# Two batches of a two-layer transformer block on one core: each batch in four banks of its own, its attention between the other's expert products, scores in fp32 on row groups

## The chip, the cores and the metric

The kernel runs on all 8 NeuronCores of one Trainium2 chip. Each core computes 2 of the 16 batches; the cores don't talk to each other. The metric is the device time of the slowest core in microseconds. The kernel before takes 129.46 us (median of three runs, 128.09 to 129.56).

## The reference

`x` is 16 batches of 128 tokens by 128 features. There are two layers, each an attention with residual and a mixture of experts with residual:

```
x = x + attention0(layernorm(x), ctx, ctx, tau, delta)     # 16 heads of 8 features
x = x + experts0(layernorm(x))    # 8 experts 128 -> 512 -> 128, relu, top 2, softmax over those two
x = x + attention1(layernorm(x), ctx, ctx, tau, delta)
x = x + experts1(layernorm(x))    # 8 experts, exact gelu, softmax over all, top 2, renormalised
scores = (q . k * tau[batch] + delta[batch, key]) / sqrt(8);  probs = softmax(scores)
```

Keys and values come from `ctx`, not from `x`, so they depend on no earlier layer. Only `x` (through q, the experts' input and the router) makes the chain. Both layers compute all 8 experts for all tokens; the router's weights (zero for the six unpicked) multiply the experts' outputs. Weights, inputs and outputs are fp32.

## The kernel before

Every tensor is stored with 128 partitions; a core holds both batches side by side (T = 256 tokens). TensorE walks one list, `PE_ORDER`, made of `ATTENTION_ORDER[layer]` (a written string) and `experts_order(layer)`. ScalarE, VectorE, GpSimd and the SyncE DMA queue have their own programs, and semaphores tie them together. Each engine works strictly in the order of its program.

The steps of an attention, for batch b, by the names used in the lists: `xT1` transposes the normalised x; `qp` projects it; `qs` (before) moves the queries into four units of 4 heads, each head in a band of 32 partitions of which 8 hold its features; `kp`, `ks` do the same for the keys. These moves are matmuls with 0/1 matrices (`sel`), and as they run in the rounded type fp32r, each operand is split into a high and a low part (`q_hi`, `q_lo`, `k_hi`, `k_lo`), L348 to L350 and L383, L384. Two further rows of each band carry the key's shift (`delta`) and minus the row's maximum, so that they are added by the matmul itself. `A` (L402) computes the scores of a unit with queries on the output's partitions, one matmul of 512 columns against `k_blocks`, in which the keys of the four heads stand block by block with zeros elsewhere; VectorE takes the maxima (L705). `mT` (L409, L413) turns the maxima and adds the queries. `B` (L424) computes the scores again, keys on the partitions, with the maxima in, 4 matmuls of 128 columns for each unit; ScalarE takes the exponential (L608). `PV` (L440) multiplies with the values, 32 output partitions for each matmul, four heads beside each other in column groups; a column of ones gives the denominators. `pT` (L449) turns the result, VectorE divides, `oT` (L455) turns it back, `wo` (L460) is the output projection. VectorE adds it to x (L728), takes mean and variance (L688 to L694), GpSimd the inverse deviation (L295), VectorE normalises (L698), `xT2` transposes.

The experts: `lg` are the router's logits, `H` (L497) the first product of an expert, 4 matmuls over both batches (256 columns), ScalarE applies relu or gelu (L639), `Y` (L509) is the second product, 4 matmuls of 128 columns for each batch, VectorE weighs it into x (L802). `gT` and `gb` add the experts' output bias. All four fp32 matmul kinds here show as two records each in the trace.

PSUM is 8 banks: four for units, two for PV, two that the small steps take in turn. In the expert stage three are for H and three for Y. `F:n` and `W:n` in `ATTENTION_ORDER` are fillers (L325): matmuls of 256 bf16 columns on a tile of zeros, `W` four at a time counted by one, whose results nobody reads. They stand where TensorE would wait. `F:30` stands at the start.

DMAs: SyncE's queue loads early_sb (x, identity, tau, biases), ctx_w_sb, sel_raw, late_sb, the first expert and attn_w_sb, then waits for the keys, spreads them into `k_blocks` with four DMAs, loads seven experts, and does the same again for layer 1. ScalarE's queue loads extra_sb, rows_sb (output biases, broadcast to all partitions) and b2_sb. An ACT_TABLE_LOAD loads ScalarE's table for the next function.

## Time and profile before

| | us |
|---|---|
| median of 3 runs (range) | 129.46 (128.09 to 129.56) |
| the profiled execution's own time | 129.12 |
| its span on the slowest core, core 7 | 127.3 |
| spans of the cores | 121.4 to 127.3 |
| TensorE busy | 115.8 |
| its fillers (L325), 154 records | 24.6 |
| first products H (L497), 128 records | 31.1 |
| second products Y (L509), 256 records | 30.8 |
| VectorE busy / ScalarE busy | 54.0 / 56.4 |

The time of an execution is a little longer than the span of its slowest core, as it includes what lies around the first and the last instruction. A group's busy time is the union of its records, so that overlapping records count once, while the mean of one record counts from its start to its result. Busy time of TensorE includes the fillers. All times below are us from the start of core 7's span.

### The profile page before, as it was taken

To read this page: it belongs to the slowest core of one execution; us is meant where nothing else is said; L and a number is where in the kernel's file an instruction comes from. 1 tells how busy PE (TensorE), PEld (TensorE's weight loads), DVE (VectorE), ACT (ScalarE), POOL (GpSimd) and SP (SyncE) were. 2 spreads that over 40 slices of the span, in tenths; PEclk is the share of its full clock that TensorE was granted. 3 is DMA by queue.
4 is the path that set the end of the run, shared out by engine and by line. 5 is a ranking of instruction groups with operands and counts; after the bars stand their busy time and mean duration, and the time that the engine had idled before them with its cause. 6 is when DMAs were issued, how large, how long until landed. Compare 5 with 4: busy or idle time off the path is not lost.

```text
span 127.3 us, 2295 instructions; the slowest of 8 cores (121.4 to 127.3 us)
## 1 busy us (share of the span) xinstructions
PE 115.8 (91%) x882; PEld 97.9 (77%) x882; DVE 54.0 (42%) x172; ACT 56.4 (44%) x131; POOL 11.4 (9%) x18
## 2 busy tenths in 40 slices
PE   6813699999999999999999999999899999999992
PEld 4611588898677889999999766888768978999991
DVE  6551866955261623311113529843534335111122
ACT  2103572376444841555550152557518435544420
POOL 8430000000021000000000300000112600000000
PEclk9996556999999999999999999999999999999999
DMA  4979136997002899950000000000000000000001
GB/s 100 108 69 342 41 68 152 309 407 309 1 0 53 137 264 413 418 207 0 0 0 5 0 0 0 0 5 0 0 0 5 0 0 3 0 0 5 0 0 41
DMA packets 5290, 11.02 MB, mean 87 GB/s; under 512 B 536, under 2 KB 2848, under 8 KB 5280
## 3 DMA queue, kind: packets, MB, share of 16 engines
q1 hardware_dynamic: 4976, 10.54, 26.1%
q10 hardware_dynamic: 304, 0.34, 3.2%
q8 instruction: 7, 0.11, 0.4%
q14 instruction: 3, 0.02, 0.1%
HBM read 9.96 MB, written 0.13 MB: 79 GB/s over the span
## 4 chain that ended last, share of the span: by engine, by line
PE 71%; DMA 8%; DVE 7%; issue 6%; POOLq 2%; ACT 1%; POOL 1%; SPq 1%; ACTq 0%; DVEq 0%
PE bank L509 21%; PE bank L497 18%; DMA sel_raw<-sel 8%; PE bank L325 6%; PE bank L424 6%; PE bank L440 3%; PE bank L402 3%; POOLq L113 2%; PE bank L449 2%; PE bank L383 1%; PE bank L413 1%; POOL rstd L295 1%; PE bank L384 1%; DVE neg_max L705 1%; PE bank L481 1%
## 5 line engine op out<-in xcount | busy, mean ns | idle before, releaser
L639 ACT ACTIVATE hidden<-bank,late_sb 128x256 f32<-128x256 f32 x64 | 28.2, 474 | 25.5 <-PE bank L497 25.4
L509 PEld LDWEIGHTS bank<-w_sb,hidden 128*128 128x128 f32 x256 | 30.6, 192 | 0.7
L497 PE MATMUL bank<-xt,w_sb 128*128 128x256 f32 x128 | 31.1, 385 | 0.0
L509 PE MATMUL bank<-w_sb,hidden 128*128 128x128 f32 x256 | 30.8, 275 | 0.0
L325 PE MATMUL bank<-warm 128*128 128x256 bf16 x154 | 24.6, 297 | 1.1 <-DVE warm L838 1.1
L497 PEld LDWEIGHTS bank<-xt,w_sb 128*128 128x128 f32 x128 | 22.2, 190 | 4.2 <-ACT xt L528 0.4
L802 DVE SCALAR_TENSOR_TENSOR early_sb<-bank,gates,early_sb 128x128 f32<-128x128 f32 x32 | 9.8, 346 | 29.1 <-PE bank L509 28.8
L325 PEld LDWEIGHTS bank<-warm 128*128 128x128 bf16 x154 | 15.8, 108 | 5.1 <-DVE warm L838 1.1
L295 POOL TENSOR_TENSOR rstd<-var_eps,minus_half 128x1 f32<-128x1 f32 x8 | 4.4, 559 | 84.4 <-DVE var_eps L694 84.4
L705 DVE TENSOR_REDUCE neg_max<-bank 128x4 f32<-128x512 f32 x16 | 10.2, 684 | 3.7 <-PE bank L402 3.5
L608 ACT ACTIVATE probs<-bank 128x512 f32<-128x512 f32 x16 | 8.7, 598 | 4.3 <-PE bank L424 4.3
L424 PE MATMUL bank<-q_max,k_blocks 128*128 128x128 f32 x64 | 8.8, 280 | 0.1
L424 PEld LDWEIGHTS bank<-q_max,k_blocks 128*128 128x128 f32 x64 | 7.8, 191 | 1.3 <-issue 0.8
L402 PE MATMUL bank<-k_blocks,q_tile 128*128 128x512 f32 x16 | 7.1, 492 | 0.0
L570 ACT ACTIVATE q_tile<-bank,late_sb 128x256 fp32r<-128x256 f32 x8 | 3.6, 474 | 3.3 <-PE bank L384 3.1
L440 PE MATMUL bank<-probs,v_sb 128*32 128x128 f32 x128 | 4.7, 277 | 0.0
L383 PE MATMUL bank<-q_hi,sel_q 128*128 128x256 f32 x8 | 3.0, 374 | 1.3 <-DVE q_lo L682 1.3
L536 ACT ACTIVATE xn<-bank,tau_sc 128x128 f32<-128x128 f32 x4 | 1.4, 365 | 5.8 <-PE bank L368 5.7
L583 ACT ACTIVATE sel_k<-sel_raw 128x256 fp32r<-128x256 f32 x1 | 0.4, 416 | 7.9 <-DMA sel_raw<-sel 7.9
L440 PEld LDWEIGHTS bank<-probs,v_sb 128*32 128x32 f32 x128 | 3.1, 109 | 0.6 <-ACT probs L608 0.3
L402 PEld LDWEIGHTS bank<-k_blocks,q_tile 128*128 128x128 f32 x16 | 3.2, 217 | 0.5 <-ACT q_tile L570 0.3
L336 PE MATMUL bank<-ctx_w_sb 128*128 128x256 f32 x2 | 0.7, 431 | 3.1 <-DMA ctx_w_sb<-ctx_w 3.1
(108 smaller groups left out, 105.6 us busy)
## 6 DMA issues: line engine op xcount, KB each, us to landing
w_sb<-experts SPq DMA_DIRECT2D x16, 512.0 KB, 8.3
k_blocks<-q_max SPq DMA_DIRECT2D x4, 128.0 KB, 3.0
attn_w_sb<-attn_w SPq DMA_DIRECT2D x1, 384.0 KB, 10.9
ctx_w_sb<-ctx_w SPq DMA_DIRECT2D x1, 257.0 KB, 7.8
sel_raw<-sel SPq DMA_DIRECT2D x1, 256.0 KB, 9.9
k_blocks<-q_max SPq DMA_DIRECT2D x4, 64.0 KB, 2.1
early_sb<-early SPq DMA_DIRECT2D x1, 195.0 KB, 4.7
extra_sb<-extra ACTq DMA_DIRECT2D x1, 193.0 KB, 4.9
```

Of the source, the lines that this page charges most:

```text
L295: pool.tensor_tensor(rstd[:, at], var_eps[:, at], minus_half[:, at], ALU.pow).then_inc(rstd_ready, 1)
L325: pe.matmul(bank[to][:, 0:T], warm[:, 0:P], warm[:, :], start=True, stop=True)
L383: pe.matmul(dst, sel_q[:, 0, j, :], q_hi[:, :], start=True, stop=False)
L402: pe.matmul(unit_bank[j][:, :], q_tile[:, j, tokens(b)], k_blocks[:, b, j, :, :].rearrange("p u t -> p (u t)"), start=True, stop=True).the ...
L424: last = pe.matmul(unit_bank[j][:, u * P:(u + 1) * P], k_blocks[:, b, j, u, :], q_max[:, b, j, :], start=True, stop=True)
L440: last = pe.matmul(pv_bank[b][quadrant(u), j * P:(j + 1) * P], v_sb[:, layer, b, HG * j + u, :], probs[:, b, j, u * P:(u + 1) * P], start= ...
L497: pe.matmul(h_bank[m % H_BANKS][:, 0:T], w_sb[:, layer, e, c * P:(c + 1) * P], xt2[:, :], start=True, stop=True).then_inc(h_full, 1)
L509: last = pe.matmul(y_half(layer, e, b), hidden[:, e % 2, c, tokens(b)], w_sb[:, layer, e, FF + c * P:FF + (c + 1) * P], start=c == 0, stop ...
L608: act.activation(probs[:, b, j, :], unit_bank[j][:, :], ACT.Exp).then_inc(b_free, 1)
L639: act.activation(hidden[:, e % 2, c, :], h_bank[(e * FC + c) % H_BANKS][:, 0:T], func, bias=late_sb[:, C_B1 + m:C_B1 + m + 1]).then_inc(hi ...
L705: dve.tensor_reduce(neg_max[:, b, j * HG:(j + 1) * HG], unit_bank[j][:, :].rearrange("p (u s) -> p u s", s=P), AX.X, ALU.max, negate=True) ...
L802: dve.scalar_tensor_tensor(out=X[:, b, :], in0=y_half(layer, e, b), scalar=gates[:, b, e:e + 1], in1=X[:, b, :], op0=ALU.mult, op1=ALU.add ...
```

## The change

- The PSUM banks are split by batch: batch 0 has banks 4 to 7, batch 1 banks 0 to 3. Within its four, a batch's steps take fixed banks (`banks_of`); semaphores count the uses of each bank.
- Every step is for one batch. `H` and `Y` come in halves of two matmuls of 128 columns (`H:layer,b,expert,half`), and four hidden tiles take turns. The router, the normalisation and the output bias are for one batch too.
- `ORDER` is one written list for TensorE, in which an attention of one batch stands between the expert products of the other: batch 1's of layer 0 among batch 0's products of layer 0, then layer 1's batch 0 among batch 1's products of layer 0, then layer 1's batch 1 among batch 0's products of layer 1. Layer 0's batch 0 stands alone at the start and batch 1's products of layer 1 alone at the end. The orders of ScalarE, VectorE and GpSimd are written out likewise.
- The scores are fp32. The weights of q and k are spread on the chip (`spread`) into bands of 32 columns, so that the projection puts each head into its band of 32 partitions at once. `A` and `B` are 16 matmuls each, on the 32 partitions of one head, the four heads of a unit in the four banks of the batch. The high and low parts, `sel`, `qs`, `ks`, `k_blocks` and its DMAs go. `mT` transposes the maxima only, and VectorE adds the queries (`queries_with_maxima`). `PV` takes one head of each of the four units.
- There are 15 fillers at the start and none after them.
- All experts' weights are issued at once behind attn_w_sb and late_sb. ctx_sb moves to ScalarE's queue, in front of a small shifts_sb and rows_sb.
- The attention's output bias is added to x one batch at a time, at the points written in VectorE's order.

The diff, cut to the orders and the steps that matter:

```diff
+ORDER = """
+fill:15,7,0 key0:0,0 key0:0,1 shift:0 xT1:0,0 key0:1,0 q:0,0,0 key0:1,1 q:0,0,1 xT1:0,1 q:0,1,0 A:0,0 q:0,1,1 value:0 key1:0
+key1:1 mT:0,0,0 mT:0,0,1 value:1 key1:2 B:0,0,0 B:0,0,1 key1:3 PV:0,0,0 PV:0,0,1 pT:0,0,0 PV:0,0,2 pT:0,0,1 PV:0,0,3 pT:0,0,2
+pT:0,0,3 A:0,1 oT:0,0 wo:0,0 xT2:0,0 lg:0,0 mT:0,1,0 mT:0,1,1 H:0,0,0,0 H:0,0,0,1 H:0,0,1,0 Y:0,0,0,0 H:0,0,1,1 Y:0,0,0,1
+B:0,1,0 B:0,1,1 H:0,0,2,0 H:0,0,2,1 PV:0,1,0 PV:0,1,1 pT:0,1,0 PV:0,1,2 pT:0,1,1 PV:0,1,3 pT:0,1,2 Y:0,0,1,0 pT:0,1,3 Y:0,0,1,1
+H:0,0,3,0 oT:0,1 H:0,0,3,1 wo:0,1 Y:0,0,2,0 H:0,0,4,0 H:0,0,4,1 Y:0,0,2,1 Y:0,0,3,0 xT2:0,1 H:0,0,5,0 lg:0,1 H:0,0,5,1 Y:0,0,3,1
+H:0,0,6,0 Y:0,0,4,0 H:0,0,6,1 Y:0,0,4,1 H:0,0,7,0 H:0,0,7,1 gT:0,0 H:0,1,0,0 gb:0,0 Y:0,0,5,0 Y:0,0,5,1 Y:0,0,6,0 Y:0,0,6,1
+Y:0,0,7,0 Y:0,0,7,1 H:0,1,0,1 H:0,1,1,0 Y:0,1,0,0 H:0,1,1,1 Y:0,1,0,1 xT1:1,0 H:0,1,2,0 q:1,0,0 q:1,0,1 H:0,1,2,1 Y:0,1,1,0
...
+H:1,0,3,0 Y:1,0,1,1 A:1,1 H:1,0,3,1 H:1,0,4,0 Y:1,0,2,0 Y:1,0,2,1 H:1,0,4,1 Y:1,0,3,0 mT:1,1,0 mT:1,1,1 Y:1,0,3,1 B:1,1,0
+B:1,1,1 gT:1,0 PV:1,1,0 PV:1,1,1 pT:1,1,0 PV:1,1,2 pT:1,1,1 PV:1,1,3 pT:1,1,2 pT:1,1,3 oT:1,1 H:1,0,5,0 wo:1,1 H:1,0,5,1
...
             sp.dma_start(early_sb[:, :], early).then_inc(in_early, 16)
-            sp.dma_start(ctx_w_sb[:, :], ctx_w).then_inc(in_ctx_w, 16)
-            sp.dma_start(sel_raw[:, :, :], sel).then_inc(in_sel, 16)
+            sp.dma_start(ident_sb[:, :], ident_q).then_inc(in_ident, 16)
+            sp.dma_start(attn_w_sb[:, :], attn_w).then_inc(in_attn_w, 16)
             sp.dma_start(late_sb[:, :], late).then_inc(in_late, 16)
-            sp.dma_start(w_sb[:, 0, 0, :], experts[0]).then_inc(in_expert[0][0], 16)
-            sp.dma_start(attn_w_sb[:, :], attn_w).then_inc(in_attn_w, 16)
...
+            for layer in range(LAYERS):
+                for e in range(EXPERTS):
+                    sp.dma_start(w_sb[:, layer, e, :], experts[layer * EXPERTS + e]).then_inc(in_expert[layer][e], 16)
...
+                    for j in range(UNITS):
+                        for u in range(HG):
+                            last = pe.matmul(bank[first_bank(b) + u][:, columns(j)], q_tile[quadrant(u), b, j, :],
+                                             k_tile[quadrant(u), layer, b, j, :], start=True, stop=True)
+                    last.then_inc(attn_full, 1)
                 elif kind == "mT":
+                    layer, b, half = piece[1:]
+                    for u in range(HG):
+                        pe.wait_ge(*read_out(("A", layer, b), first_bank(b) + u))
+                    for n in range(2):
+                        last = pe.transpose(bank_of(piece)[:, columns(n)], max_cols[:, b, 2 * half + n, :], ident)
+                    last.then_inc(attn_full, 1)
                 elif kind == "B":
...
+                    layer, b, half = piece[1:]
+                    pe.wait_ge(*read_out(("mT", layer, b, half)))
+                    for j in range(2 * half, 2 * half + 2):
+                        for u in range(HG):
+                            last = pe.matmul(bank[first_bank(b) + u][:, columns(j)], k_tile[quadrant(u), layer, b, j, :],
+                                             q_max[quadrant(u), b, j, :], start=True, stop=True)
+                    last.then_inc(attn_full, 1)
...
+                    for j in range(UNITS):
+                        last = pe.matmul(bank_of(piece)[quadrant(j), 0:P], v_sb[:, layer, b, HG * j + u, :],
+                                         probs[:, b, u, columns(j)], start=True, stop=True)
+                    last.then_inc(attn_full, 1)
...
+                elif kind == "H":
+                    layer, b, e, half = piece[1:]
+                    if e == 0:
+                        pe.wait_ge(*read_out(("xT2", layer, b)))
+                    if half == 0:
+                        pe.wait_ge(in_expert[layer][e], 16)
+                    for n in range(2):
+                        last = pe.matmul(bank_of(piece)[:, columns(n)], w_sb[:, layer, e, columns(2 * half + n)], xt2[:, b, :],
                                          start=True, stop=True)
...
+                    layer, b, e, half = piece[1:]
+                    pe.wait_ge(*read_out(("H", layer, b, e, half)))
+                    for c in range(2 * half, 2 * half + 2):
+                        last = pe.matmul(y_of(layer, b, e), hidden_of(layer, b, e)[:, c, :],
+                                         w_sb[:, layer, e, FF + c * P:FF + (c + 1) * P], start=c == 0, stop=c == FC - 1)
+                    if half:
+                        last.then_inc(y_full, 1)
...
-            act.dma_start(extra_sb[:, :], extra).then_inc(in_extra, 16)
+            act.dma_start(ctx_sb[:, :], ctx_w).then_inc(in_ctx, 16)
+            act.dma_start(shifts_sb[:, :], shifts).then_inc(in_shifts, 16)
             act.dma_start(rows_sb[:, :], rows.partition_broadcast(P)).then_inc(in_rows, 16)
             act.dma_start(b2_sb[:, :, :], b2.rearrange("e (a d) -> e a d", a=LAYERS)).then_inc(in_b2, 16)
...
+            def exponential(layer, b, u):
+                act.wait_ge(*full(("B", layer, b, 1)))
+                n = first_bank(b) + u
+                act.activation(probs[:, b, u, :], bank[n][:, :], ACT.Exp).then_inc(reading(("B", layer, b, 0), n), 1)
+            def heads(layer, b, u):
+                piece = ("PV", layer, b, u)
+                act.wait_ge(*full(piece))
+                act.activation(heads_t[:, b, u, :], bank_of(piece)[:, 0:P], ACT.Copy).then_inc(reading(piece), 1)
...
+            spread(0, "k"); spread(0, "q"); turned(0, 0); queries(0, 0); turned(0, 1); spread(1, "k"); spread(1, "q"); queries(0, 1)
+            values(0); keys(0); values(1); exponential(0, 0, 0); exponential(0, 0, 1); exponential(0, 0, 2); exponential(0, 0, 3)
+            keys(1); heads(0, 0, 3); stream(0, 0); router_exponential(0); hidden_units(0, 0, 0, 0); hidden_units(0, 0, 0, 1)
+            hidden_units(0, 0, 1, 0); hidden_units(0, 0, 1, 1); exponential(0, 1, 0); exponential(0, 1, 1); exponential(0, 1, 2)
+            exponential(0, 1, 3); hidden_units(0, 0, 2, 0); hidden_units(0, 0, 2, 1); heads(0, 1, 3); hidden_units(0, 0, 3, 0)
...
+            hidden_units(0, 1, 2, 1); hidden_units(0, 1, 3, 0); hidden_units(0, 1, 3, 1); hidden_units(0, 1, 4, 0)
+            hidden_units(0, 1, 4, 1); hidden_units(0, 1, 5, 0); exponential(1, 0, 0); exponential(1, 0, 1); exponential(1, 0, 2)
...
+            hidden_units(1, 0, 2, 1); queries(1, 1); hidden_units(1, 0, 3, 0); hidden_units(1, 0, 3, 1); load_table(ACT.Exp, 1)
+            exponential(1, 1, 0); exponential(1, 1, 1); exponential(1, 1, 2); exponential(1, 1, 3); load_table(ACT.Gelu, 2)
+            heads(1, 1, 3); hidden_units(1, 0, 4, 0); hidden_units(1, 0, 4, 1); hidden_units(1, 0, 5, 0); hidden_units(1, 0, 5, 1)
...
+                at = HROWS * u + ROW_MAX
+                dve.tensor_reduce(max_cols[:, b, :, at], bank[n][:, :].rearrange("p (j s) -> p j s", s=P), AX.X, ALU.max, negate=True)\
+                   .then_inc(reading(("A", layer, b), n), 1)
...
+            statistics(0, 0, 0); statistics(0, 0, 1); aggregate(0, 0, 0); aggregate(0, 0, 1); guard_variance(0, 0, 0)
+            guard_variance(0, 0, 1); query_biases(); normalise(0, 0, 0); add_attention_bias(0, 0); shift_rows(); keys(0, 0)
+            keys(0, 2); keys(0, 1); keys(0, 3); normalise(0, 0, 1); keys(1, 0); queries(0, 0); add_attention_bias(0, 1); keys(1, 1)
+            keys(1, 2); keys(1, 3); maximum(0, 0, 0); maximum(0, 0, 1); maximum(0, 0, 2); maximum(0, 0, 3); queries(0, 1)
+            queries_with_maxima(0, 0, 0); queries_with_maxima(0, 0, 1); heads(0, 0, 0); heads(0, 0, 1); heads(0, 0, 2)
+            denominators(0, 0); softmax_end(0, 0); turned_heads(0, 0); maximum(0, 1, 0); add_to_stream("wo", 0, 0)
+            statistics(0, 1, 0); aggregate(0, 1, 0); guard_variance(0, 1, 0); maximum(0, 1, 1); normalise(0, 1, 0); maximum(0, 1, 2)
+            maximum(0, 1, 3); router(0, 0, 0); router(1, 0, 0); router(2, 0, 0); router(3, 0, 0); router(4, 0, 0); router(5, 0, 0)
+            router(6, 0, 0); router(7, 0, 0); router(8, 0, 0); router(9, 0, 0); router(10, 0, 0); router(11, 0, 0); router(12, 0, 0)
...
```

The functions on the three engines named in these orders do for one batch or one head what the line of the same purpose did before: `heads` copies the PV result of one head of each unit, three on VectorE and the fourth on ScalarE; `keys(half)` on ScalarE copies half of layer 1's keys with two activations of 256 columns; `hidden_units` are two activations of 128 columns; `stream` copies the turned x; `statistics`, `aggregate`, `guard_variance`, `inverse_deviation` and `normalise` are the five steps of a normalisation.

## Rows read from the trace of the kernel before

**Rows 1.** The page, part 1: busy us (share of the span) and instructions.

```profile
PE 115.8 (91%) x882; PEld 97.9 (77%) x882; DVE 54.0 (42%) x172; ACT 56.4 (44%) x131; POOL 11.4 (9%) x18
```

**Rows 2.** The cores: span and mean granted TensorE clock.

```profile
core 6: 121.4 us, clock 1.000
core 7: 127.3 us, clock 0.960
```

**Rows 3.** Stages: length, busy us by engine, clock, DMA share, GB/s.

```profile
15.90:39.80 23.90, 23.65 (x203) 19.12 (x203) 13.93 (x39) 12.63 (x31) 1.13 (x2) 0.89 0.51 168
39.80:69.90 30.10, 30.10 (x205) 27.39 (x205) 8.23 (x31) 14.16 (x33) 0.00 (x0) 1.00 0.48 157
69.90:94.90 25.00, 23.79 (x222) 18.26 (x221) 13.88 (x41) 11.21 (x23) 2.19 (x4) 1.00 0.00 1
```

**Rows 4.** The fillers (L325) in one stage, the same columns.

```profile
69.90:94.90 25.00, 10.90 (x77) 1.00 0.00 1
```

**Rows 5.** Chain of waits: start, us, what; x counts merged records.

```profile
28.84 0.36 PE bank L440 x8
31.14 1.01 PE bank L440 x32
...
64.57 1.73 PE bank L497 x8
66.30 3.59 PE bank L509 x32
...
85.44 1.49 PE bank L424 x12
86.93 0.46 PE bank L449 x4
...
91.89 0.30 DVE early_sb L728
...
92.99 0.58 POOL rstd L295
...
125.01 0.35 DVE early_sb L802
```

**Rows 6.** Timeline, 12 to 15 us: start, busy us, engine, line.

```profile
12.24 0.61 ACT L536 ACTIVATE xn<-bank,tau_sc 128x128 f32<-128x128 f32 x2
...
13.87 0.31 PEld L348 LDWEIGHTS bank<-k_hi,sel_k 32*128 32x128 f32 x4 [0.23 <-issue]
13.87 0.60 PE L348 MATMUL bank<-k_hi,sel_k 32*128 32x256 f32 x4
...
14.47 0.44 PE L350 MATMUL bank<-extra_r,unit_r 32*128 32x256 f32 x4
```

**Rows 7.** DMA issues, KB and us to landing; core 6, then 7.

```profile
rows_sb<-rows ACTq DMA_DIRECT2D x1, 132.0 KB, 5.5
rows_sb<-rows ACTq DMA_DIRECT2D x1, 132.0 KB, 8.9
```

**Rows 8.** TensorE in short stretches, the columns of rows 3.

```profile
5.90:9.00 3.10, 0.01 (x1) 1.00 0.79 58
...
10.50:12.70 2.20, 0.01 (x1) 0.57 0.93 373
...
15.90:20.50 4.60, 4.57 (x19) 0.50 0.30 59
...
21.00:24.00 3.00, 3.00 (x24) 0.99 0.92 283
```

**Rows 9.** Groups by form: busy us, mean ns of one, idle before, releaser.

```profile
L802 DVE SCALAR_TENSOR_TENSOR early_sb<-bank,gates,early_sb 128x128 f32<-128x128 f32 x32 | 9.8, 346 | 29.1 <-PE bank L509 28.8 <-issue 0.2
L705 DVE TENSOR_REDUCE neg_max<-bank 128x4 f32<-128x512 f32 x16 | 10.2, 684 | 3.7 <-PE bank L402 3.5
L608 ACT ACTIVATE probs<-bank 128x512 f32<-128x512 f32 x16 | 8.7, 598 | 4.3 <-PE bank L424 4.3
...
L616 ACT ACT_TABLE_LOAD x1 | 1.3, 1283 | 0.0
```

More of the change, by code:

```diff
@@ new lines, in count_uses @@
+def count_uses():
+    uses, full, ended = {}, {}, [0] * 8
+    counts = {"attention": 0, "first": 0, "second": 0}
+    for piece in PE_ORDER:
+        if piece[0] == "fill":
+            uses[piece] = {piece[2]: ended[piece[2]]}
+            continue
+        uses[piece] = {}
+        for n in banks_of(piece):
+            uses[piece][n] = ended[n]
+            ended[n] += 1
+        group = {"H": "first", "Y": "second"}.get(piece[0], "attention")
+        if group != "second" or piece[4] == 1:
+            counts[group] += 1
+        full[piece] = counts[group]
+    return uses, full
@@ L112, in build, with turn_of @@
+USES, FULL = count_uses()
+def turn_of(layer, b, e):
+    return (layer * NB + b) * EXPERTS + e
+def build(nc, early, ctx_w, ident_q, shifts, rows, late, b2, attn_w, experts, out):
     stack = ExitStack()
@@ new lines, in keys @@
+            def keys(half):
+                act.wait_ge(*full(("key1", 2 * half + 1)))
+                if half == 0:
+                    act.wait_ge(in_early, 16)
+                for j in (2 * half, 2 * half + 1):
+                    at = E_BK + UNITS + j
+                    ins = act.activation(k_tile[:, 1, :, j, :], bank[1 + half][:, (j % 2) * T:(j % 2 + 1) * T]
+                                         .rearrange("p (b t) -> p b t", b=NB), ACT.Identity, bias=early_sb[:, at:at + 1])
+                ins.then_inc(reading(("key1", 2 * half)), 1)
@@ new lines, in keys @@
+            def keys(b, j):
+                piece = ("key0", b, j // 2)
+                if j % 2 == 0:
+                    dve.wait_ge(*full(piece))
+                if (b, j) == (0, 0):
+                    dve.wait_ge(*read_out(("shift", 0)))
+                ins = dve.scalar_tensor_tensor(out=k_tile[:, 0, b, j, :], in0=bank_of(piece)[:, columns(j % 2)],
+                                               scalar=early_sb[:, E_BK + j:E_BK + j + 1], in1=shift_tile[:, tokens(b)],
+                                               op0=ALU.add, op1=ALU.add)
+                if j % 2:
+                    ins.then_inc(reading(piece), 1)
```

1103 lines of the change are left out of this document (453 added, 650 removed), and 7 rows, old and new, of the table ATTENTION_ORDER.

## The prediction

> **What bounds the kernel now.** The page first: TensorE is busy 91% of the span, VectorE 42%, ScalarE 44% [rows 1]. The cores next: 121.4 to 127.3 us, and the shortest is the one whose TensorE clock never fell [rows 2]. I work on core 7, the longest. The stages show what the 91% hides [rows 3]: layer 0's attention runs to 39.8; its expert products fill 39.8 to 69.9 without a gap; layer 1's attention takes 25.0 us; then the last expert products. In those 25.0 us the fillers alone are busy 10.9 us [rows 4], and 1.2 us are idle: 12.1 of 25.0 us is time in which TensorE has nothing to do for either batch. The chain of waits gives the prices [rows 5]. An expert is 8 records of 256 columns in 1.73 us and 16 of 128 columns in about 1.79 us (an fp32 matmul is two records), so 3.52 us for both batches; sixteen are 56.3 us. Those must stay. What can go is the empty half of the attention.
>
> **Part by part.**
>
> *Expert products.* One batch at a time, all on 128 columns: per expert and batch 16 records at 3.59/32 = 0.112 us, for a half piece (4 records) 0.445 us. 128 half pieces are 57.0 us, 0.7 more than now.
>
> *Scores.* A is 4 matmuls of 512 columns before the change, B 16 of 128, 12 of them in 1.49 us, 2.0 us a batch [rows 5]. Both become 16 fp32 matmuls on 32 rows, 32 records. If four row groups run together, a batch's A or B is 8 times 0.112 = 0.9 us; if not, 3.56 us. No row shows fp32 in row groups; those are the bounds. The nearest rows: four key-spreading matmuls on 32 rows start together at 13.87, all four take 0.60 us with their four weight loads in 0.31 us, and the third of each set starts 0.6 us after the first, in four different banks [rows 6]; at 256 columns and half clock one alone streams for 0.21 us, so twelve in a row would need 2.56 us, and they took 1.04. That is full overlap, loads included, for the rounded type. For fp32 in column groups, PV: 32 records in 1.01 us and 8 in 0.36 [rows 5], 0.22 per four matmuls and 0.13 fixed. I take 0.9 us, plus 0.13 for each change of shape.
> The Trainium skill, "TensorE: Matmul & The Clock Gate", section on LDWEIGHTS, says that a load's time goes by its columns and not by its rows. By that alone the loads of A and B, all of 128 columns, would gain nothing from having 32 rows and the sum would be that of the serial rival below; the four loads in 0.31 us are what speaks for the overlap.
>
> *Rest of an attention*, per batch, an fp32 matmul of 128 columns at 0.22 and a transpose at 0.115 (four in 0.46) [rows 5]: q, 4 matmuls, 0.89; mT, 4 transposes, 0.46; PV in four pieces with pT between, 1.5, and 0.6 for changes; xT1, oT, wo, xT2, lg, gT, gb 1.15; A and B with their changes 2.1. Sum 6.7 us. After the first expert product there remain two full ones (layer 1), 4.2 us of batch 1 in layer 0, and 0.6 of batch 0: 18.2 us. Removed with them: high and low parts, qs and ks, k_blocks and its eight DMAs, all fillers but 15.
>
> *Until the first expert product* (now 39.8). VectorE's order puts the bias addition, which waits for rows_sb, ahead of the keys. rows_sb becomes third on ScalarE's queue; before the change it is second, issued at 1.2, and lands 8.9 us later on core 7, 5.5 on core 6 [rows 7]. In front of it 197 KB will stand in place of 193, and SP's queue moves 267 KB (early_sb, identity and Wq) first in place of 452 (early_sb, ctx_w_sb): I take 9.6 (bounds: core 6's 6.7, and 11, core 7's with 0.9 for the later issue). Then on VectorE shift rows, four keys, a normalisation, a key, two queries, each 0.26 to 0.4, the weighing on 128 columns being 0.35 [rows 9]: 13.1. Batch 1's q lies before A on TensorE, so A starts at 13.6; the clock is at half level by then, as now [rows 8], so A takes 1.8 and is read at 15.6. Four maxima of 0.65 to 0.68 [rows 9]: 18.3. TensorE in this time does value and two layer 1 keys, 4.3 us at half clock, so mT follows at 18.5; q_max 0.85, B: 21.3. Four exponentials of 0.60 [rows 9], 2.4 with the hand-over: 23.7. The fourth head copy stands on ScalarE behind keys(1), 0.9 more, then A of batch 1 (1.05) is in front of oT: 26.1. turned_heads, wo, and batch 1's first maximum in front of the addition: 27.8. From that addition to the transpose is 2.1 us in layer 1 now (91.89 to the end of the inverse deviation at 93.57, and 0.4) [rows 5]; two more maxima come before mT of batch 1, which is ahead of the first H: 31.8, with 0.4 of reserve for batch 1's queries at half clock. So 8.0 us earlier.
>
> *Waits between there and the end.* I walked the written order with 0.445 per half piece, 0.2 from a matmul's issue to its reader, 0.63 for two hidden activations (two on 128 columns took 0.61 [rows 6]). First pieces of a run: H of expert 1 needs the bank that hidden 0 is read from, 0.5 each time. Layer 0, batch 0's products with batch 1's attention: the fourth head copy stands behind four hidden activations, 0.5; oT follows two short pieces, 0.5; small ones 0.4: 1.9. Batch 1's products with layer 1's batch 0: mT waits for the maxima 0.3, the head copy behind hidden and a table load (1.28 [rows 9]) 0.4, the rest 0.6: 1.3. Layer 1's batch 0 with batch 1's attention: between B and oT no expert piece stands at all, while ScalarE does 4 exponentials, a table load and the copy: 4.1 us against 2.2 us of PV and pT, and 0.9 until oT; with the others 4.4. Last run 0.4 us. Sum 8 us, less 0.3 that overlaps: 7.7.
>
> *End.* From the last weighing at 125.0 to 127.3, 2.3 us, unchanged.
>
> *At nothing:* expert DMAs are issued without waits; all are on one queue, and 8 MB at the 157 to 168 GB/s of now [rows 3] are there by about 60 us against a first need of layer 1 at 74. VectorE, busy 42% [rows 1], gets twice as many small router steps; ScalarE 128 activations of 128 columns in place of 64 of 256: per half piece pair 0.63 of 0.89 us. If the cover goes, H waits for ScalarE.
>
> **Sum.** 31.8 + 57.0 + 18.2 + 7.7 + 2.3 = 117.0 us span, against 127.3. The profiled execution took 129.12, so 118.8; the median of the runs shown is 0.34 higher: **119.2 us**. The forecast's own range, waits at half to one and a quarter and rows_sb at its bounds, is 114.5 to 122.
>
> **Rivals.**
> 1. *The clock stays low* (0.27). Core 7 was idle from 5.9 to 9.0, its clock fell after 10.5 and came back only behind 4.6 us without a gap, 15.9 to 20.5, which the fillers made dense [rows 8]. After the change TensorE has about 40% work between 21 and 31.8. Then its parts of the chain there take 2.2 us more and the first 5 us of expert products run at 1.2 GHz, 2.4 lost: 123.8. Against: key1 and value make 13.6 to 18.5 dense, and the gaps are under 2.5 us.
> The Trainium skill, the same page, section "HAM oscillation", says that gaps between bursts send TensorE back to the half clock, which speaks against taking fillers out; by that rule alone the sum is this rival's.
> 2. *Waits twice as long* (0.13): each engine is in order, and one late weighing or head copy holds all that follows. 7.7 us more: 126.9. For it: now 12.1 us of one attention find no cover [rows 4]. Against: here 0.9 us of expert work stands at most joints.
> 3. *Row groups don't run together in fp32* (0.08), the slower side: 32 groups of four at 0.89 in place of 0.22, all on TensorE, 21.3 us: 140.5. It decides from a group of four taking 0.54 us: below, still no slower than now.
> 4. *Better* (0.10): rows_sb lands as on the quick cores and half of the waits vanish: 114.
> That row groups are not used at all cannot be: the operands are written by quadrant.
>
> **How the numbers follow.** The forecast has 0.42. Under 113.5 is 0.03 of rival 4; above 127.5 are rival 3 and 0.06 of rival 2: range 113.5 to 127.5. A measurement here tells about 2%, 126.9 to 132.0 being no change: faster 0.42 + 0.27 + 0.10 + 0.06 = 0.85, same 0.06, slower 0.09.
>
> **What would show it.** A's and B's 16 matmuls in about 1 us each at full clock (0.9 and two changes); the first expert product at 31.8 on the slowest core; VectorE's bias addition waiting for rows_sb until about 9.6; expert half pieces at 0.445 without loss; a hole of about 3 us before oT of layer 1's batch 1; PEclk at half from 10 to 18 and full after. It is wrong if the clock is low at 25 us, if the attention's steps slip behind ScalarE's hidden work, or if four row groups take over 0.3 us.

## The result and the profile after

The changed kernel takes **139.04 us** (median of five runs, 137.97 to 139.31) beside 129.31 of the kernel before: ratio 1.074, interval 1.066 to 1.083. It is slower by 9.7 us, where 119.2 and an upper end of 127.5 were forecast. The profiled execution took 138.08 us, 1.8 more than its span. Ratios throughout leave disturbed executions out while medians hold them, so the two can differ.

Part 1 of the page and the slices of the clock, of the slowest core:

```profile
PE 121.7 (89%) x1057; PEld 102.2 (75%) x1057; DVE 59.6 (44%) x209; ACT 62.4 (46%) x183; POOL 10.8 (8%) x19
PEclk9955555555555599999999999999999959999999
```

TensorE is 5.9 us longer busy than before [rows 1] although nearly all fillers are gone (24.6 us of records). The reason is in the second row: half clock from the third slice to the fourteenth, 7 to 48 us, and again at about 110. The cores (span, mean granted clock):

```profile
core 0: 126.9 us, clock 0.933
core 1: 128.6 us, clock 0.920
core 2: 132.6 us, clock 0.974
core 3: 132.4 us, clock 0.897
core 4: 136.3 us, clock 0.837
core 5: 128.6 us, clock 0.920
core 6: 129.1 us, clock 0.960
core 7: 136.1 us, clock 0.987
```

Cores 4 and 7 are equally long, at 0.84 and 0.99. Either the clock is not the cause or core 7's column is wrong, and the records decide. TensorE's timeline of core 7 (start, busy us, instruction, records), and a window of it (busy us of PE, PEld, DVE, ACT, POOL; granted clock; DMA share; GB/s):

```profile
1.06 3.38 PE L310 MATMUL bank<-warm 128*128 128x256 bf16 x15 [1.06 <-DVE warm L750]
5.17 2.08 PE L320 MATMUL bank<-ctx_sb,spread_sb 128*128 128x128 f32 x8 [0.72 <-ACT spread_sb L453]
...
15.44 2.09 PE L360 MATMUL bank<-k_tile,q_tile 32*128 32x128 f32 x32
22.00:26.00 4.00, 4.00 (x13) 2.84 (x14) 0.85 (x2) 0.96 (x3) 0.00 (x0) 1.00 0.99 321
```

A's 32 records (L360) take 2.09 us, as on core 4 at clock 0.50; at full clock they take 1.17. Before it, the fillers took 0.22 us each (0.11 at full clock) and the first keys (L320) 2.08, where core 4 needed 1.16 with a clock that had come up. So core 7 was at half clock from its first filler to 48 us, and its clock column shows none of this; on every core it shows 1.00 under these first fillers too. I therefore read the clock from durations of known groups. (The Trainium skill, "TensorE: Matmul & The Clock Gate", section "Seeing it yourself", warns that clock events in a trace can be unreliable; this trace agrees, 2.09 us under a column of 1.00.)

The chain of waits on core 4 up to the first expert product:

```profile
1.75 9.27 DMA rows_sb<-rows
...
11.04 0.29 DVE early_sb L605
11.34 0.34 DVE shift_tile L569
...
11.72 1.22 PE bank L320 x4
...
15.72 2.02 PE bank L360 x32
17.74 1.15 PE bank L349 x4
18.90 0.85 PE bank L336 x4
19.75 1.15 PE bank L329 x2
20.90 1.15 PE bank L330 x2
22.05 1.15 PE bank L329 x2
23.20 1.15 PE bank L330 x2
24.35 0.85 PE bank L368 x4
...
28.36 2.02 PE bank L375 x32
...
44.69 2.79 PE bank L421 x12
```

VectorE waits for rows_sb (L605, the output bias), and TensorE waits behind it for the shift tile (L569). Then the chain is TensorE alone: q of batch 1 (L349), value (L336), two pieces key1, each a shift product on 2 rows (L329) and a key product (L330), and the transposed maxima (L368). The first H (L421) is at 44.7; on the cores 35.4 to 44.5, before 33.8 to 39.8. Core 1's timeline shows the idle time ahead of key0:1,1, and core 4's windows that TensorE has none in 17 to 22 and 26 to 31 us:

```profile
12.16 1.22 PE L320 MATMUL bank<-ctx_sb,spread_sb 128*128 128x128 f32 x4 [3.72 <-DVE shift_tile L569]
```

```profile
17.00:22.00 5.00, 5.00 (x29) 3.25 (x25) 3.12 (x6) 0.38 (x1) 0.00 (x0) 0.50 0.98 349
26.00:31.00 5.00, 5.00 (x39) 3.19 (x38) 0.00 (x0) 0.94 (x3) 0.00 (x0) 0.50 1.01 338
```

The records also show what the clock was ahead of that wait. On cores 0, 1, 3 and 5 it was full by 6.6 us and fell in the wait. On core 4 it fell ahead of the wait, at about 7.2 us, and on cores 2, 6 and 7 it had not come up at all: 15 fillers stand at the start where 30 stood before the change. On all eight A took 2.09 us.

Later on core 4, layer 1 (chain of waits):

```profile
72.48 1.17 PE bank L360 x32
...
77.90 1.10 PE bank L375 x32
...
103.68 2.06 ACT probs L493 x4
...
105.77 0.86 ACT L526
...
107.17 0.27 ACT heads_t L498
107.44 0.04 issue
107.48 0.34 PE bank L390
```

At full clock A (L360) and B (L375) take 1.1 to 1.2 us. The last rows are the hole: exponentials, table load, the last head copy, then the last pT. TensorE is idle there for 0.50, 0.69 and 0.77 us, and the expert pieces behind it take 0.85 us in place of 0.45.

### The profile page after: what moved, and what is told of

It reads as the page before. It is cut to its first block, busy times and chain, and to the rows that moved or that the text cites. A ratio compares the mean times of both kernels' runs of the same rounds, so it can differ in the third digit from the quotient of the medians.

```text
span 136.3 us, 2824 instructions; the slowest of 8 cores (126.9 to 136.3 us)
## 1 busy us (share of the span) xinstructions
PE 121.7 (89%) x1057; PEld 102.2 (75%) x1057; DVE 59.6 (44%) x209; ACT 62.4 (46%) x183; POOL 10.8 (8%) x19
## 4 chain that ended last, share of the span: by engine, by line
PE 81%; DMA 7%; ACT 4%; DVE 3%; issue 2%; ACTq 1%; POOL 0%
PE bank L421 23%; PE bank L428 22%; DMA rows_sb<-rows 7%; PE bank L360 5%; PE bank L349 4%; PE bank L375 4%; PE bank L330 3%; PE bank L384 3%; PE bank L329 3%; PE bank L390 3%; PE bank L368 2%; PE bank L398 2%; ACT probs L493 2%; PE bank L343 1%; PE bank L336 1%
## 5 line engine op out<-in xcount | busy, mean ns | idle before, releaser
L517 ACT ACTIVATE hidden<-bank,late_sb 128x128 f32<-128x128 f32 x128 | 39.1, 367 | 29.1 <-PE bank L421 28.9
L421 PE MATMUL bank<-xt,w_sb 128*128 128x128 f32 x256 | 40.6, 291 | 0.5 <-ACT hidden L517 0.5
L428 PE MATMUL bank<-w_sb,hidden 128*128 128x128 f32 x256 | 38.2, 284 | 0.0
L421 PEld LDWEIGHTS bank<-xt,w_sb 128*128 128x128 f32 x256 | 35.3, 203 | 1.6 <-ACT hidden L517 1.1
L627 DVE TENSOR_REDUCE max_cols<-bank 128x4 f32<-128x512 f32 x16 | 10.1, 685 | 4.6 <-PE bank L360 4.6
L349 PE MATMUL bank<-xt,spread_sb 128*128 128x128 f32 x32 | 6.9, 366 | 0.4 <-ACT xt L460 0.4
L390 PE MATMUL bank<-ident_sb,heads_t 128*128 128x128 f32 x16 | 5.6, 352 | 1.4 <-ACT heads_t L498 0.7
L320 PE MATMUL bank<-ctx_sb,spread_sb 128*128 128x128 f32 x16 | 3.4, 360 | 3.8 <-DVE shift_tile L569 2.7
L360 PE MATMUL bank<-k_tile,q_tile 32*128 32x128 f32 x128 | 6.5, 359 | 0.3
L349 PEld LDWEIGHTS bank<-xt,spread_sb 128*128 128x128 f32 x32 | 5.7, 258 | 1.2 <-ACT xt L460 0.8
L360 PEld LDWEIGHTS bank<-k_tile,q_tile 32*128 32x128 f32 x128 | 5.6, 254 | 1.0 <-issue 1.0
L320 PEld LDWEIGHTS bank<-ctx_sb,spread_sb 128*128 128x128 f32 x16 | 2.8, 250 | 4.4 <-DVE shift_tile L569 3.0
L375 PE MATMUL bank<-q_max,k_tile 32*128 32x128 f32 x128 | 5.6, 321 | 0.2 <-DVE q_max L634 0.2
L375 PEld LDWEIGHTS bank<-q_max,k_tile 32*128 32x128 f32 x128 | 4.8, 220 | 1.3 <-issue 0.7
```

The source lines that it names most:

```text
L320: last = pe.matmul(bank_of(piece)[:, columns(n)], spread_unit(0, "k", 2 * half + n), ctx_t[:, tokens(b)], start=True, stop=True)
L349: last = pe.matmul(bank_of(piece)[:, columns(n)], spread_unit(layer, "q", 2 * half + n), xt[:, b, :], start=True, stop=True)
L360: last = pe.matmul(bank[first_bank(b) + u][:, columns(j)], q_tile[quadrant(u), b, j, :], k_tile[quadrant(u), layer, b, j, :], start=True, ...
L375: last = pe.matmul(bank[first_bank(b) + u][:, columns(j)], k_tile[quadrant(u), layer, b, j, :], q_max[quadrant(u), b, j, :], start=True, s ...
L390: pe.transpose(bank[first_bank(b)][:, columns(u)], heads_t[:, b, u, :], ident).then_inc(attn_full, 1)
L421: last = pe.matmul(bank_of(piece)[:, columns(n)], w_sb[:, layer, e, columns(2 * half + n)], xt2[:, b, :], start=True, stop=True)
```

## The experiments

Three theories stood after the result: (a) the clock: TensorE idle while VectorE waits for the bias, half clock after it; (b) the lateness of VectorE itself; (c) missing fillers as such. These edits are named below (orders shown in part):

```diff
 START, FIRST and HOLE: fillers
-fill:15,7,0 ... q:0,0,0 key0:1,1
+fill:30,7,0 ... q:0,0,0 fill:14,0,1 key0:1,1
-PV:0,0,2 ... PV:0,0,3 ... pT:0,0,3 A:0,1 oT:0,0 wo:0,0 xT2:0,0 lg:0,0 mT:0,1,0
+fill:2,0,2 PV:0,0,2 ... fill:2,0,3 PV:0,0,3 ... fill:4,0,4 pT:0,0,3 A:0,1 fill:2,7,5 oT:0,0
+fill:4,7,6 wo:0,0 fill:16,7,7 xT2:0,0 fill:2,5,8 lg:0,0 fill:8,5,9 mT:0,1,0
-pT:1,1,2 pT:1,1,3 oT:1,1
+pT:1,1,2 fill:9,1,10 pT:1,1,3 fill:6,1,11 oT:1,1
 BIAS: VectorE's order
-normalise(0, 0, 0); add_attention_bias(0, 0); shift_rows()
+normalise(0, 0, 0); shift_rows()
-queries(0, 0); add_attention_bias(0, 1); keys(1, 1)
+queries(0, 0); keys(1, 1)
-keys(1, 3); maximum(0, 0, 0)
+keys(1, 3); add_attention_bias(0, 0); add_attention_bias(0, 1); maximum(0, 0, 0)
```

### What the loss is made of

**START, FIRST and HOLE.** 

> The changed kernel with fillers put back where TensorE waits: 30 at the start, 14 while the keys wait for rows_sb, 34 in the sparse part of the first attention, 15 in the hole of layer 1's batch 1. Clock theory (the changed kernel loses because TensorE runs its first attention at half clock): the first expert product moves from 44.5 us on the slowest core to 33 to 36, the half-clock stretch at 109 us goes, and the time is 125 to 129 us. Order theory (it loses to the waits between engines written into the new orders, whatever the clock): fillers change less than 2 us, 137 to 141 us.

Measured: 135.2 us (128.3 to 136.5), between the two ranges. In the profiled execution two cores kept half clock for 23.9 us and had their first H at 45.3 and 45.7; the other six had it at 33.7 to 36.6. The 14 fillers took 1.7 us and left up to 2.6 us of the wait idle.

**BIAS.** 

> The changed kernel with VectorE's two additions of the attention bias moved behind the keys, so that shift rows and keys no longer wait for rows_sb (landing at about 11 us). No fillers added. Clock theory: A starts about 2.5 us earlier, but all of it at half clock, and a busier TensorE before 11 us may keep or lose the clock: 135 to 138 us. Rows theory (the wait for rows_sb is the main part of the miss): 128 to 132 us.

Measured: 126.63 us (126.2 to 129.7), ratio 0.978 (0.973 to 0.982), better than either range. Moving two VectorE instructions is worth 12.4 us by the medians. But some cores still lose the clock. Core 6, whose first H was at 36.5, lost it with no long gap (windows; the gaps before it were 0.33 and 0.51 us):

```profile
12.00:14.00 2.00, 1.49 (x7) 0.72 (x6) 2.00 (x6) 1.05 (x4) 0.00 (x0) 1.00 0.99 291
14.00:16.00 2.00, 2.00 (x5) 1.14 (x5) 1.27 (x4) 0.00 (x0) 0.00 (x0) 0.55 1.02 348
```

**All four edits.** 

> Both edits together: fillers back and the bias addition behind the keys. If the two costs are separate, the time is that of the fillers alone less 2 to 3 us: 122 to 127 us. If the fillers alone hide the wait for rows_sb, it equals the fillers alone within 1 us.

Measured: 124.15 us, ratio 0.959 (0.955 to 0.963), clock 1.00 on all cores, first H at 31.8 to 33.3.

**The kernel before, without any filler behind its first 30.** 

> The kernel before with all fillers behind the first 30 removed and nothing else changed. Clock theory: the clock falls in layer 1's attention, where fillers were 10.9 of 25.0 us, and stays low into the expert products; also between 10 and 40 us: 136 to 143 us, so that the changed kernel is to be compared with this one. Order theory: within 1% of the kernel before, 128 to 130.5 us.

Measured: 132.82 us, ratio 1.029 (1.023 to 1.035). The old order loses 3.6 us without its fillers (129.26 beside it), between the two ranges; its cores have a mean clock of 0.87 to 0.93 where those with the fillers have 0.96 to 1.00. (c) alone does not give 9.7.

**All fillers, with the idle time ahead of key0:1,1 wholly filled, bias as changed** (`fill:14,0,1` becomes `fill:36,0,1`). 

> The bias additions stay where the change put them, ahead of the keys on VectorE, so the keys are as late as in the changed kernel; but the fillers ahead of key0:1,1 are 36 (about 4 us, more than the longest wait there), so that TensorE never stands idle while VectorE waits for rows_sb. This separates two parts of the loss. Theory clock (the half clock after that idle stretch is the loss, the lateness of VectorE itself is small): every core keeps the full clock, first H at 34 to 35.5 us (the walk's 31.8 plus up to 3 us of late keys), time 126 to 127.5 us. Rival lateness (the late keys themselves are the loss, and moving the bias addition helped for that): first H stays at 40 us or later on the slowest core though the clock is full, time 131 us or more. Third: if the clock still falls on some cores with TensorE busy all the time, idling is not what lowers it, time 133 to 136 us as with the 14 fillers.

Measured: 126.63 us, ratio 0.982 (0.977 to 0.986), clock 1.00 on all cores, first H at 34.1 to 35.7. This separates the theories: with VectorE as late as in the changed kernel (L605 at 10.7 to 11.4 us, there at 10.6 to 11.6), the full clock gives 12.4 us back. The lateness itself (b) is at most the 2.5 us to the kernel with all four edits. A part of these is the block itself, which outlasts the wait: on core 0 VectorE's shift tile was done at 11.5, and key0:1,1 began at 13.7.

**The changed kernel with that one block of 36 fillers alone.** 

> The changed kernel with one addition: 36 fillers ahead of key0:1,1, so that TensorE is busy in the one place where it stood idle while VectorE waited for rows_sb; the start keeps its 15 fillers, and nothing else is added. Theory (that one idle stretch is what turned nearly all of the first part to half clock): most cores full from about 9 us on, first H at 33.5 to 36 us, 127 to 130 us; the waits of up to 2 us behind it cost at most a stretch of 3 to 7 us at half clock each. Rival (the clock falls at the later waits just as well, so fillers are needed all along the first attention): 133 us or more.

Measured: 130.76 us (128.2 to 135.6), ratio 1.000 (0.993 to 1.006). A took 1.17 us on all cores and the first H was at 33.2 to 36.7. A block of 4 us in the one wait gave back 8.3 us of the 9.7 by the medians, and all of it by the ratio. It does two things: where the clock was full it keeps it, and on cores 1, 3 and 4, where the work just ahead of it ran at half clock, it brings it back (4.9, 5.4 and 5.1 us for the block against 4.1 elsewhere). The clock fell again between 30 and 40 us and near 100.

### What keeps the clock low while TensorE is busy

In the changed kernel B took 1.17 us on cores 0, 1, 5 and 6, so the clock was back by 22 us there, and 2.09 on the other four. Each of these puts a block behind A:0,0, where the clock has already fallen.

**40 bf16 fillers** (`A:0,0 fill:40,0,1 q:0,1,1`). 

> The changed kernel with 40 fillers (bf16, 256 columns) right behind A:0,0, that is behind the place where the clock has already fallen, to ask whether it is the kind of work there (fp32 in small tiles, row groups, 2-row products) that leaves the clock low for 20 to 40 us though TensorE is busy all the time. At half clock 40 fillers take about 8.5 us, at full clock 4.3, of which the waits for the maxima hide about 2. Theory kind-of-work: the clock comes back during the fillers, on all cores by about 25 us; first H of the slowest core at 39 to 42 us in place of 44.5, time 133 to 137 us. Rival (what keeps it low is not the kind of work; it comes back at its own time, on some cores only at 48 us): the fillers only add: 143 us or more, first H at 50 us on the slowest core.

Measured: 135.01 us, ratio 1.045 (1.041 to 1.049). Forty added products made the changed kernel 4 us faster: the clock was full on all cores by 22 us, B took 1.17 on all, first H at 38.7 to 41.0.

**40 fp32 products of 128 rows** (the filler multiplies `ctx_t[:, 0:P]` with itself). 

> As the kernel with 40 bf16 fillers behind A:0,0, but the fillers are fp32 products (128 rows, 128 columns each, 0.11 us at full clock, as long as the bf16 ones with 256 columns). It asks which trait of the work brings the clock back. Theory dense-is-enough (40 products back to back on all rows of the array, whatever their type): the same as with bf16 fillers, clock back on all cores by 22 us, 134 to 136 us. Rival type (fp32 products do not bring it back; only bf16 does, and the attention's own fp32 products therefore leave it low as well): on several cores half clock to 30 us and beyond, 40 fillers at 0.21 us cost 8.5 us, 143 us or more.

Measured: 139.69 us. Neither total fits: an fp32 product is two records, so the block was twice as long as I had written. The clock was back on all cores by 21 us, so the type is not the trait.

**20 products of 2 rows** (the filler is the shift product). 

> As the kernel with 40 fp32 products of 128 rows behind A:0,0 (clock back on all cores by 21 us, the block 9.9 to 10.4 us long), but the block is 20 products of 2 rows by 256 columns, the form of the shift product that stands ahead of each key product of layer 1 (L329). Theory rows (products on few rows of the array do not bring the clock back, and the changed kernel's own block of shift products is why it stayed low): on several cores half clock through the block, which takes 12 us, B at 2.0 us, 141 us or more. Rival (a TensorE that is busy is enough, whatever the rows): full clock by 21 us on all cores, block 8 to 10 us, 137 to 139.5 us.

Measured: 156.67 us, ratio 1.217 (1.209 to 1.224). Core 4's timeline and window:

```profile
17.38 17.27 PE L311 MATMUL bank<-shifts_sb 2*128 2x256 f32 x40
17.00:35.00 18.00, 18.00 (x54) 13.75 (x51) 2.48 (x4) 0.00 (x0) 0.00 (x0) 0.50 0.98 337
```

TensorE counts as busy for 18.00 of 18 us and stays at half clock, on all eight cores: cores 0 and 7 have 1.00 in the column and the same 17.27 us. Theory rows holds; the block, expected at 12 us, was mis-sized.

**A:0,0 computed six times over.** 

> The same question for the other form that is new in the change: A:0,0 is computed six times over in place of once (192 products of 32 rows in row groups, four banks side by side; the result is the same). Theory groups (products in row groups do not bring the clock back): the six take 12 us at half clock on most cores and what follows stays at half clock, B at 2.0 us, 143 us or more. Rival: the clock comes back during them by 21 us, they take 8 to 9 us, B 1.1 us on all cores, 137 to 139.5 us.

Measured: 140.3 us (135.6 to 144.1, no ratio). The clock came back during the block on all cores, on core 4 by 15 us and on the others by 18 to 22 (from about 28 records in a microsecond to 44), so row groups are not what keeps it low. Core 0 shows something else (timeline, then windows):

```profile
23.92 0.95 PE L360 MATMUL bank<-k_tile,q_tile 32*128 32x128 f32 x24 [2.03 <-issue]
```

```profile
24.00:25.00 1.00, 1.00 (x25) 0.88 (x25) 0.07 (x1) 0.00 (x0) 0.00 (x0) 1.00 1.00 360
25.00:30.00 5.00, 5.00 (x15) 2.82 (x15) 3.05 (x6) 0.38 (x1) 0.00 (x0) 0.54 1.01 354
```

It fell again in value, at about 25.4 us, and stayed low through key1, the mix with the 2-row products, busy 5.00 of 5.00 us. Ahead of it TensorE stood idle from 21.9 to 23.9 us (all 192 records of A are in the trace), so this core does not tell whether the gap or the mix lowered the clock. The 192 products that the expectation speaks of are records: 96 matmuls, 80 of them added.

**The changed kernel, its shift products on 128 rows** (semaphore increments left out of the diff).

```diff
-        shifts_sb = sb("shifts_sb", [2, N_SHIFTS])
+        shifts_sb = sb("shifts_sb", [P, N_SHIFTS])
-            act.dma_start(shifts_sb[:, :], shifts)
+            act.wait_ge(shift_zeros, 1)
+            act.dma_start(shifts_sb[0:2, :], shifts)
+            dve.memset(shifts_sb[:, :], 0.0).then_inc(shift_zeros, 1)
             dve.memset(warm[:, :], 0.0)
```

> The changed kernel with its 15 fillers and its early bias additions, and one trait altered: shifts_sb has 128 partitions, zero below the first two, so that each shift product (L314, L329) runs on 128 rows in place of 2, in the same time and with the same result. TensorE still stands idle for the bias, so the clock still falls before A. Theory (the 2-row products between value and the keys of layer 1 are what leaves the clock low although TensorE is busy): the clock comes back on all cores by about 21 us, as it did on three cores of the changed kernel; A 2.0 us, but B 1.1 us everywhere, first H at 35 to 37 us, 130 to 133 us. Rival (those products are too few to matter, some cores come back only after 28 to 48 us as before): 138 to 139.5 us, first H of the slowest core at 44 us.

Measured: **129.96 us**, ratio to before 1.006 (1.002 to 1.009): 9.1 us below the changed kernel, with 15 fillers and the bias as early as there. TensorE on core 7 (timeline):

```profile
12.78 1.22 PE L321 MATMUL bank<-ctx_sb,spread_sb 128*128 128x128 f32 x4 [4.99 <-DVE shift_tile L571]
...
16.71 2.09 PE L361 MATMUL bank<-k_tile,q_tile 32*128 32x128 f32 x32
...
19.97 0.60 PE L330 MATMUL bank<-shifts_sb 128*128 128x256 f32 x2
20.40 0.59 PE L331 MATMUL bank<-ctx_sb,spread_sb 128*128 128x256 f32 x2
...
23.54 1.17 PE L376 MATMUL bank<-q_max,k_tile 32*128 32x128 f32 x32
```

The idle time is there (3.7 to 5.6 us on seven cores). On these the clock is low behind it (A 2.09), and it is back at 18 to 21 us: B took 1.17 on every core. First H at 34.7 to 36.4 there; on core 3, where the wait was only 1.0 us, A took 1.17 and the first H was at 30.3. This one profile does not tell what the padding did: on five of the seven cores the clock was back in q:0,1,1 or value, ahead of the first padded product of layer 1 (L330), and only on cores 4 and 5 in it. The spans of all executions tell it. In the changed kernel 16 of 40 core spans are above 132 us; here, in eleven executions, none of 88 is above 128.6. A second gain is in it: products of one shape follow each other in 0.44 us, those that alternate between 2 and 128 rows in 0.62 (full clock), so eight give up to 1.5 us. The rest, by subtraction 7.6 us or more, is the clock.

### What was reachable

**START and BIAS.** 

> The bias additions moved behind the keys, and 30 fillers at the start in place of 15; no other filler. Theory: what matters is that TensorE is busy from the start on and not idle for the bias; the later waits of 0.5 to 2 us do not cost the clock: clock 1.00 on nearly all cores, 124.2 to 125 us. Rival: the waits for the maxima and for the exponentials lower the clock too, as they did in the kernel with the moved addition and 15 fillers (126.6 us): 125.5 to 127 us, with half-clock stretches of 3 to 7 us on some cores.

Measured: 124.21 us, ratio 0.964 (0.959 to 0.970), in the theory's range, but with the clock at 0.97 on each core: it was lost once, behind the hole.

**START, FIRST and BIAS, no HOLE.** 

> As the kernel with the bias additions moved and all fillers, but without the 15 fillers in the hole of layer 1's batch 1. Theory: the hole there costs the clock, as the half-clock expert products behind it in the changed kernel did: 125.5 to 127 us (a stretch of 3.4 to 7 us at half clock is worth 1.7 to 3.4 us). Rival: without fillers the hole is too short to matter here, 123.5 to 124.3 us (0.3 us or so less, as no filler stands in front of the transposes).

Measured: 125.51 us, ratio 0.973 (0.968 to 0.979) against 0.959 with HOLE. Half clock behind the hole on four cores.

**START, BIAS and HOLE.** 

> The bias additions behind the keys, 30 fillers at the start, and the 15 fillers in the hole of layer 1's batch 1; no fillers in the first attention. With the two former alone (124.2 us) the clock was full but for 3.4 us behind that hole (four half pieces of the experts at 0.85 us in place of 0.45). Theory: the fillers in the hole keep the clock, 1.7 us less: 122.3 to 122.8 us. Rival: they stand in front of the transposes and cost what they save: 124 us.

Measured: 122.64 us, ratio 0.949 (0.946 to 0.952), as expected. Each core still lost the clock at 28 to 31 us, around the first H.

**START, FIRST, BIAS, and expert pieces in the hole.** ScalarE turns H:1,0,4 before the Exp table; `Y:1,0,3,1 Y:1,0,4,0` stand behind B:1,1, and `Y:1,0,4,1 H:1,0,5,0 H:1,0,5,1` ahead of pT:1,1,3. 

> As the kernel with the bias additions moved and fillers at the front, and in the hole of layer 1's batch 1 real work in place of the 15 fillers: H:1,0,4,1 is turned into hidden units before the Exp table is loaded, and Y:1,0,3,1, Y:1,0,4,0, Y:1,0,4,1, H:1,0,5,0 and H:1,0,5,1 stand behind B:1,1. Theory (TensorE is the bound everywhere behind the first H, so work that moves into a wait comes off the end): 1.64 us of fillers and some 0.6 us of waiting go, 122 to 122.8 us, the clock full. Rival (the chain of exponentials, table load and last heads on ScalarE sets the end of the hole; the two hidden units ahead of the Exp table make the exponentials late by about 0.5 us): 123.5 to 124.5 us, no gain.

Measured: 126.66 us, 2.5 slower than with fillers there; both theories missed. The chain of waits on core 4 behind wo (L398):

```profile
97.80 0.47 PE bank L398 x2
...
98.62 0.31 DVE stats L586
...
99.40 0.56 POOL rstd L280
...
99.98 0.36 DVE xn L598
```

The pieces had been the cover of the normalisation; taken from there, they left 2.2 us of waiting from 98.3, in which TensorE had only two half pieces and stood idle for 1.3 us. Behind it the clock fell on three cores. The hole was moved, not closed.

**START, BIAS, and the pieces shared between both waits** (`H:1,0,6,0 wo:1,1 Y:1,0,5,0 H:1,0,6,1 Y:1,0,5,1 gb:1,0 H:1,0,7,0 Y:1,0,6,0 H:1,0,7,1 xT2:1,1`, with ScalarE's and VectorE's orders to match). 

> The bias additions behind the keys, 30 fillers at the start, and expert work of batch 0 shared out over both waits of layer 1's batch 1: Y:1,0,4,0 ahead of PV:1,1,0, Y:1,0,4,1 and H:1,0,5,0 and H:1,0,5,1 ahead of pT:1,1,3 (the hole), and H:1,0,6,0 to H:1,0,7,1 with Y:1,0,5 and Y:1,0,6,0 ahead of xT2:1,1 (the wait for addition, statistics, deviation and normalisation behind the output product, which opened when too much was moved out of it into the hole). Theory: both waits are filled, about 2 us off the 124.2 us of the kernel without it, and the clock stays: 121.5 to 122.8 us. Rival: batch 0's remaining fifteen half pieces (6.7 us) are too few for both waits (some 4.5 and 4 us), or a VectorE or ScalarE step comes late: 123.5 to 125 us.

Measured: 122.96 us, ratio 0.950 (0.948 to 0.953), between the two ranges and the same as fillers in the hole.

**START, BIAS, HOLE and 18 fillers** (`wo:0,0 fill:18,7,7 xT2:0,0`). 

> Bias additions behind the keys, 30 fillers at the start, 15 in layer 1's hole, and 18 ahead of xT2:0,0, where TensorE waits some 2.7 us for addition, statistics, deviation and normalisation. Without these 18 (122.6 us) every core fell to half clock at 27 to 30 us for 3.4 to 6.8 us, over the first expert product (H:0,0 at 30.3 us, its first 12 products 2.79 us in place of 1.6). Theory: they keep the clock, 1.3 to 1.7 us less, 121 to 121.5 us. Rival: the 18 fillers outlast the wait, or the clock falls elsewhere: 122.3 us or more.

Measured: 121.50 us (121.41 to 121.61), ratio 0.941 (0.936 to 0.945); the clock full, first H at 29.3 to 30.7.

**The same with the shared pieces in place of HOLE.** 

> As the former, with expert work of batch 0 in the waits of layer 1's batch 1 in place of the 15 fillers. Theory: the same gain ahead of the first H, 121.3 to 121.8 us, as the two ways to fill the hole stood 0.3 us apart before. Rival: 122.7 us or more.

Measured: **121.39 us**, ratio 0.940 (0.936 to 0.944), 7.8 us below before and 17.6 below the changed kernel. Work or fillers, what counts there is that TensorE has something. Full-row shift products were not tried together with these.

## Why the prediction was wrong

The forecast's span was 117.0 and the measured one 136.3, 19.3 us more: 12.9 before the first H (44.7 in place of 31.8), 6.4 after it (91.6 in place of 85.2).

- *Row groups: right.* A and B in 1.1 to 1.2 us (1.0 forecast), where one after the other would be 3.56. Rival 3 is excluded, and half pieces took 0.45.
- *rows_sb: mis-sized.* 9.6 was taken with 11 as the bound. VectorE began at 10.6 to 11.6, and A at 15.3 to 16.2 in place of 13.6. What this costs is at most the 2.5 us between the two kernels at full clock.
- *From A to mT: the clock term was wrong.* I had A at half clock and let mT follow after 4.9 us. At full clock (the kernel with the wait filled) this stretch took 4.6 us, at half clock on core 4 8.6 us. My own 4.3 us for value and keys at half clock does not fit behind A's end at 15.4, and q:0,1,1 was not counted.
- *The return of the clock: the step that failed.* "key1 and value make 13.6 to 18.5 dense" was right, TensorE was busy without a gap, but the clock was back by 22 us on four cores only, and on core 4 at 48. I carried over from [rows 8] that work without gaps brings it back. There the work was fillers and products on 128 rows; here products on 2 rows stood in it. 20 such products alone kept it at half on all eight cores, and with all shift products on 128 rows no core stayed low (none of 88 spans above 128.6 us, where 16 of 40 were above 132). How many 2-row products it takes to keep it low is not shown. The other argument, "the gaps are under 2.5 us", missed too: the wait ahead of key0:1,1 was 2.7 to 3.7 us on six of eight cores.
- *Rival 1, the right mechanism, mis-priced.* It had 4.6 us, counting the chain behind 21 us and the first expert pieces. The changed kernel against the one with the wait filled shows 12.4 us: the whole first attention is TensorE's own chain, in which each step doubles. The Trainium skill, "TensorE: Matmul & The Clock Gate", section "HAM oscillation", says that an idle gap between bursts, when long enough, returns TensorE to half clock. This trace agrees for the fall on core 1 (3.7 us idle, then A in 2.09 us). On the two longest cores, 4 and 7, the work ahead of the wait was at half clock already. There the wait took nothing away, but filled with a block the clock was full behind it on all eight; and on all of them the size came from what followed. That 15 fillers at the start might be too few was in no rival. Putting back the 30 and nothing else was not tried.
- *Waits: 7.7 us, measured about 11.6.* In the kernel with all four edits, at full clock, it is 86.8 us from the first H to the end of the last Y, where the forecast's terms (57.0, 18.2 and 7.7) make 82.9: 3.9 more, not rival 2's doubling. On core 4 of the changed kernel it is 89.5; the other 2.7 us fit half clock around the first H and behind the hole. The hole, 5.0 forecast from B to oT, took 4.9. What I did not see is that the clock falls behind it.
- *Clock over the whole.* Forecast half from 10 to 18 us. With it full throughout and the bias where the change put it, 126.6 us was measured, 7.4 above the forecast though inside its range. Its span on the slowest core is 7.9 us above the forecast's, 3.9 of them before the first H (35.7 in place of 31.8) and 4.0 behind it. So the clock was the larger part of the miss, and not all of it. The 121.4 us of the last kernel are near the forecast only after three further edits.

## What to carry to other kernels

When fillers go, ask of each wait ahead of a long chain of TensorE work what the chain costs at twice its time; the price of a fall is the chain behind it, not the gap. An addition that waits for a late DMA belongs behind the work that feeds TensorE. Products on a few rows count as busy in the profile but left the clock low here, so zero-padding them to 128 rows, free in time, is worth trying first. Expert or other real work moved into a wait must not be the cover of the next one.

## What the runs showed of the hardware

- 20 products on 2 rows kept TensorE at half clock for 17.3 us on eight of eight cores; in the same place 40 products on 128 rows (bf16 or fp32), or 80 more on 32-row groups, brought the full clock back on all.
- 15 fillers at the start (3.1 to 3.4 us, at half clock) left three of eight cores at half clock; with 30 at the start and no idle time behind them it was full on all.
- An idle stretch of 2.8 to 3.7 us ahead of key0:1,1 was followed by half clock on cores 0, 1, 3 and 5; with it filled A ran at full clock on all eight. The clock also fell on a core with gaps of only 0.33 and 0.51 us, in the mix with 2-row products.
- The clock column can miss half clock: 1.00 on core 7 where 32 records took 2.09 us, and 1.00 on every core under the first fillers at 0.22 us each.
- Alternating 2-row and 128-row products costs 0.62 us each against 0.44 for one shape (256 columns, full clock).
- 32 fp32 records in four row groups and four banks took 1.10 to 1.17 us.
